# A fused adaptive-convolution and mixture-of-LoRA layer: the columns of the weight split 128, 484, 484 instead of 364, 366, 366

**Profiler page.** One profiled execution on the slowest core, in us unless ns is written; L12 is line 12 of the kernel. 1 busy time (PEld: TensorE's weight loads), 2 busy tenths in 40 slices (PEclk: granted clock), 3 DMA queues, 4 the chain that ended last, 5 costly groups with the idle time before them and its releaser, 6 DMA issues.

```text
span 243.0 us, 4137 instructions
## 1 busy us (share of the span) xinstructions
PE 237.2 (98%) x1384; PEld 231.3 (95%) x1384; DVE 176.8 (73%) x440; ACT 104.9 (43%) x229; POOL 9.1 (4%) x27
## 2 busy tenths in 40 slices
PE   7999999999999999999999999999999999999994
PEld 5899999989999999999999999999999999999993
DVE  1896848559999987886757865885758865885754
ACT  3858487756525334343054323343055223443120
POOL 4000014300000000000000000000000000000000
PEclk9999999999999999999999999999999999999999
DMA  6999937406260242048200770047200870055013
GB/s 168 398 403 315 409 115 256 186 9 252 113 232 3 93 138 119 0 142 261 117 0 0 260 260 0 0 154 255 109 3 0 273 246 0 1 162 185 3 55 118
DMA packets 12173, 35.31 MB, mean 145 GB/s; under 512 B 2560, under 2 KB 2944, under 8 KB 12160
## 3 DMA queue, kind: packets, MB, share of 16 engines
q1 hardware_dynamic: 12160, 35.15, 41.1%
HBM read 26.73 MB, written 8.39 MB: 145 GB/s over the span
## 4 chain that ended last, share of the span: by engine, by line
PE 81%; DVE 8%; DMA 6%; ACT 2%; issue 1%; DVEq 0%
PE z_ps L1345 8%; PE z_ps L1347 8%; PE z_ps L1346 8%; DMA w_nat<-wn_in 4%; PE z_ps L1322 3%; PE s_ps L1322 3%; PE s_ps L1346 3%; PE s_ps L1345 3%; PE z_ps L1321 3%; PE z_ps L1323 3%; PE s_ps L1321 3%; PE s_ps L1323 3%; PE s_ps L1347 3%; PE z_ps L1150 2%; PE z_ps L1151 2%; PE o_ps L1173 2%
## 5 line engine op out<-in xcount | busy, mean ns | idle before, releaser
L1150 PE MATMUL z_ps<-w_hi,xt_hi 128*128 128x366 f32 (+1 forms) x88 | 30.2, 344 | 0.0
L1151 PE MATMUL z_ps<-w_lo,xt_hi 128*128 128x366 f32 (+1 forms) x88 | 29.3, 333 | 0.0
L1152 PE MATMUL z_ps<-w_hi,xt_lo 128*128 128x366 f32 (+1 forms) x88 | 29.2, 332 | 0.0
L617 ACT ACTIVATE s_hi<-s_raw 128x512 fp32r<-128x512 f32 x24 | 15.0, 629 | 18.9 <-DVE s_raw L963 18.3
L967 DVE TENSOR_TENSOR s_lo<-s_raw,s_hi 128x512 fp32r<-128x512 f32 x24 | 16.1, 688 | 4.5 <-ACT s_hi L617 4.2
L613 ACT ACTIVATE z_hi<-z_ps 128x364 fp32r<-128x364 f32 (+1 forms) x12 | 5.7, 476 | 27.7 <-PE z_ps L1347 21.8
L1150 PEld LDWEIGHTS z_ps<-w_hi,xt_hi 128*128 128x128 f32 x88 | 16.9, 192 | 0.3 <-issue 0.2
L1151 PEld LDWEIGHTS z_ps<-w_lo,xt_hi 128*128 128x128 f32 x88 | 16.9, 192 | 0.2 <-issue 0.2
L1152 PEld LDWEIGHTS z_ps<-w_hi,xt_lo 128*128 128x128 f32 x88 | 16.8, 191 | 0.0
L1044 DVE TENSOR_TENSOR u<-u,z_ps 128x366 f32<-128x366 f32 x18 | 9.6, 533 | 9.5 <-PE z_ps L1347 9.5
L972 DVE TENSOR_TENSOR xt_lo<-xt_raw,xt_hi 128x1024 fp32r<-128x1024 f32 x11 | 13.4, 1221 | 3.6 <-ACT xt_hi L621 3.6
(11 more groups left out here) (233 smaller groups left out, 667.7 us busy)
## 6 DMA issues: line engine op xcount, KB each, us to landing
x_nat<-x_in SPq DMA_DIRECT2D x16, 512.0 KB, 4.5
xt_raw<-xt_in SPq DMA_DIRECT2D x14, 512.0 KB, 4.1
out<-out_sb SPq DMA_DIRECT2D x14, 512.0 KB, 2.9
w_nat<-wn_in SPq DMA_DIRECT2D x8, 512.0 KB, 5.7
w_raw<-wext_in SPq DMA_DIRECT2D x8, 366.0 KB, 8.9
w_raw<-wext_in SPq DMA_DIRECT2D x4, 364.0 KB, 5.9
xt_raw<-xt_in SPq DMA_DIRECT2D x4, 256.0 KB, 5.3
out<-out_sb SPq DMA_DIRECT2D x2, 329.0 KB, 2.6
```

Of the source, the lines that this page charges most:

```text
L617: nc.scalar.activation(s_hi[n][:, :], s_raw[n % 2 if n != 4 else 1][:, :], ACT.Copy).then_inc(s_hi_ready, 1)
L1150: nc.tensor.matmul(dst, hi, w_cols(w_hi, g, k), start=(k == 0), stop=False)
L1151: nc.tensor.matmul(dst, hi, w_cols(w_lo, g, k), start=False, stop=False)
L1152: last = nc.tensor.matmul(dst, lo, w_cols(w_hi, g, k), start=False, stop=(k == KC - 1))
```

**Timings so far.**

- time, median of 3 runs: 242.74 us (242.58 to 242.91)
- profiled execution, its own span: 243.0 us, 4137 instructions
- TensorE matmul, busy: 237.2 us (98%), 1384 instructions
- TensorE weight load, busy: 231.3 us (95%), 1384 instructions
- VectorE, busy: 176.8 us (73%)
- ScalarE, busy: 104.9 us (43%)
- DMA: 35.31 MB, mean 145 GB/s
- chain that ended last: PE 81%, DVE 8%, DMA 6%, ACT 2%

**Reference program.**

```python
h = gelu(cond @ W0 + b0); h = gelu(h @ W1 + b1)
att = softmax(h @ W2 + b2)                          # 32 x 8
agg_w = einsum('bk,koi->boi', att, weight)          # a 64x64 block for each sample
y = einsum('boi,bih->boh', agg_w, x) + (att @ bias_k)[:, :, None]
# y as 2048 tokens x 1024:
gate_probs = softmax(y @ gate_W.T)                  # 8 experts
weights, sel = top_k(gate_probs, 2); weights /= weights.sum()
w_dense = zeros.at[token, sel].add(weights)
h = einsum('td,erd->ter', y, A) * w_dense * 2.0     # rank 8 for each expert
out = x + y @ W_base.T + einsum('ter,eor->to', h, B)
```

**Patch.** The three column groups become 128, 484 and 484 columns wide, so the block products of the pairs are 484 wide and the plain group is 128 wide. The buffers that lie over others move to fit. In the beginning, tiles 0 and 1 both take groups 0 and 1 from each weight piece as it comes (`first_z`, with the high parts before the low part of the weight is there), tile 0 then takes group 2; the matmuls that kept TensorE occupied before the first product (`warm(4)`) are gone; the aggregate matmuls use two banks instead of four. Loads and the order of the splits on ScalarE and VectorE follow.

```diff
...
 REP = P // K
-AGG_BANK = 2
+AGG_BANK = 4
 GS = 160
-WB = 366
+WB = 484
 HK = 4
...
 G = 3
-WIDTH = [364, 366, 366]
-FIRST = [0, 364, 730]
+WIDTH = [128, 484, 484]
+FIRST = [0, 128, 612]
 NCOL = GZ + D
...
-        x_nat = over("x_nat", [P, 2, D], raw_at)
-        u2 = over("u2", [P, WB], raw_at + 8192)
-        lora2 = over("lora2", [P, 2, ER], raw_at + 11136)
+        u2 = over("u2", [P, WB], raw_at)
-        S_AT = {1: 5568, 2: 19328, 3: 9664, 4: 15232}
+        S_AT = {1: 7744, 3: 11840, 4: 17408, 2: 23232}
...
         GATE_STEPS = 13
-        Z_FIRST = [(0, 0), (1, 0), (0, 1), (0, 2), (1, 1), (1, 2)]
-        agg_banks = [o_ps[1], o_ps[2], t_ps, z_ps[2]]
+        Z_FIRST = [(0, 0), (1, 0), (0, 1), (1, 1), (0, 2), (1, 2)]
+        agg_banks = [t_ps, z_ps[2]]
         GG = 17
...
         def z_at(t, g):
-            return o_ps[0] if isinstance(t, int) and (t, g) == (0, 0) else z_ps[g]
+            return o_ps[g] if isinstance(t, int) and t == 0 else z_ps[g]
         def z_place(t, g):
...
             load_w(3)
+            load_w(4)
+            load_w(5)
             sp.dma_start(par[:, C_MLP:C_ALL], small[:, C_MLP:C_ALL]).then_inc(par_loaded, 16)
-            for n in range(PER_G, PIECES):
+            for n in range(PER_G + 2, PIECES):
                 load_w(n)
...
             load_xt(2, 0)
-            sp.wait_ge(w_lo_ready, PER_G)
-            sp.wait_ge(g_part_ready, 1)
             load_xn(0, 0)
...
                                      bias=par[:, at:at + 1]).then_inc(mlp_g, 1)
-            nc.scalar.preload_act_table(ACT.Exp)
             x1_high(0)
             w_high(1)
+            nc.scalar.preload_act_table(ACT.Exp)
+            x1_high(1)
             act.wait_ge(att_step, 1)
...
                                  accum_out=att_sum[:, 0:1]).then_inc(att_exped, 1)
-            x1_high(1)
-            for n in range(2, 2 * PER_G):
+            for n in range(2, PER_G + 3):
                 w_high(n)
             z_high(0, 0, first=True)
-            w_high(2 * PER_G)
+            w_high(PER_G + 3)
             for g in range(NG // AGG_BANK):
...
             block_high(0, 0, first=True)
-            for n in range(2 * PER_G + 1, PIECES):
+            for n in range(2 * PER_G, PIECES):
                 w_high(n)
...
             nc.scalar.activation(b_hi[:, :], out_sb[:, 0, :], ACT.Copy).then_inc(b_hi_ready, 1)
-
+            block_high(1, 1, first=True)
             z_high(0, 2, first=True)
+            lora_copy(0)
+            z_high(1, 0)
             x_high(1, 0, first=True)
-            z_high(1, 0)
+            z_high(1, 1)
             row_sum(0)
-            lora_copy(0)
-            block_high(1, 1, first=True)
             row_sum(1)
-            z_high(1, 1)
             row_sum(2)
...
             x_low(1, 0)
+            w_low(1)
             dve.wait_ge(mlp_mm, 3)
...
                                     negate=True).then_inc(att_step, 1)
-            w_low(1)
             x0_high(1)
...
             x_low(1, 1)
+            w_low(2)
+            w_low(3)
             dve.wait_ge(att_exped, 1)
...
                                     att_inv[:, 0:1], None, ALU.mult).then_inc(att_step, 1)
-            w_low(2)
-            w_low(3)
+            w_low(4)
             dve.wait_ge(att_mm, 1)
...
                                         ALU.mult).then_inc(diag_ready, 1)
+            w_low(PER_G + 1)
             nc.vector.tensor_reduce(g_part[:, :],
...
                                     AX.X, ALU.add).then_inc(g_part_ready, 1)
-            for n in range(PER_G, 2 * PER_G):
-                w_low(n)
+            w_low(PER_G + 2)
             dve.wait_ge(bias_mm, 1)
...
             z_low(0, 0)
+            w_low(PER_G + 3)
             w_low(2 * PER_G)
...
         def _(pe):
-            def z_group(t, parity, g, chunks=range(KC), by_piece=False, bank_free=False):
+            def z_group(t, parity, g, chunks=range(KC), bank_free=False):
                 if not bank_free:
...
                 for k in chunks:
-                    if by_piece and k % PC == 0:
-
-                        pe.wait_ge(w_lo_ready, PER_G * g + k // PC + 1)
                     hi = xt_hi[:, parity, k * P:(k + 1) * P]
...
             warm(2)
+
+            def first_z(t, g, q):
+
+                n = PER_G * g + q
+                dst = z_at(t, g)[:, 0:WIDTH[g]]
+                pe.wait_ge(x01_lo_ready, 1 + t + 2 * (q // 2))
+                if n == 0:
+                    pe.wait_ge(w0_hi_ready, 1)
+                else:
+                    pe.wait_ge(w_hi_ready, n)
+                for k in range(PC * q, PC * (q + 1)):
+                    nc.tensor.matmul(dst, xt_hi[:, t, k * P:(k + 1) * P], w_cols(w_hi, g, k),
+                                     start=(k == 0), stop=False)
+                    nc.tensor.matmul(dst, xt_lo[:, t, k * P:(k + 1) * P], w_cols(w_hi, g, k), start=False, stop=False)
+                pe.wait_ge(w_lo_ready, n + 1)
+                for k in range(PC * q, PC * (q + 1)):
+                    last = nc.tensor.matmul(dst, xt_hi[:, t, k * P:(k + 1) * P], w_cols(w_lo, g, k),
+                                            start=False, stop=(k == KC - 1))
+                if q == PER_G - 1:
+                    last.then_inc(z_done, 1)
+
+            first_z(0, 0, 0)
+            first_z(1, 0, 0)
             pe.wait_ge(mlp_g, 2)
...
                              start=False, stop=True).then_inc(mlp_mm, 1)
-            warm(4)
-
-            def first_z(t, q):
-                pe.wait_ge(x01_lo_ready, 1 + t + 2 * (q // 2))
-                z_group(t, t, 0, chunks=range(PC * q, PC * (q + 1)), by_piece=True, bank_free=True)
-
-            first_z(0, 0)
-            first_z(1, 0)
-            first_z(0, 1)
+            for q in range(1, PER_G):
+                first_z(0, 0, q)
+                first_z(1, 0, q)
             pe.wait_ge(att_step, 3)
...
                              ident32[:, :], start=True, stop=True).then_inc(att_mm, 1)
-            first_z(1, 1)
-            first_z(0, 2)
-            first_z(1, 2)
-            first_z(0, 3)
+            for q in range(2):
+                first_z(0, 1, q)
+                first_z(1, 1, q)
             pe.wait_ge(att_step, 4)
...
                              start=True, stop=True).then_inc(bias_mm, 1)
-            first_z(1, 3)
-
-
             pe.wait_ge(diag_ready, 2)
...
                     mm.then_inc(agg_mm, 1)
-            z_group(0, 0, 1, by_piece=True, bank_free=True)
+            for q in range(2, PER_G):
+                first_z(0, 1, q)
+                first_z(1, 1, q)
             pe.wait_ge(bias_ready, 2)
...
             o_group(0, 0, 0, bank_free=True)
-            z_group(0, 0, 2, by_piece=True, bank_free=True)
-            o_group(0, 0, 1, bank_free=True)
-
-            z_group(1, 1, 1, chunks=range(KC - 2))
+            for q in range(PER_G):
+                first_z(0, 2, q)
             pe.wait_ge(ident_ready, 1)
             transpose_lora(0)
-            z_group(1, 1, 1, chunks=range(KC - 2, KC), bank_free=True)
+            pe.wait_ge(z_lo_ready, 2)
+            o_group(0, 0, 1, bank_free=True)
+            z_group(1, 1, 2, chunks=range(PC), bank_free=True)
+            pe.wait_ge(z_lo_ready, 3)
             o_group(0, 0, 2, bank_free=True)
...
             lora_groups(0)
-            z_group(1, 1, 2, chunks=range(PC))
+            z_group(1, 1, 2, chunks=range(PC, 2 * PC), bank_free=True)
             o_group(1, 1, 0)
-            z_group(1, 1, 2, chunks=range(PC, KC), bank_free=True)
+            z_group(1, 1, 2, chunks=range(2 * PC, KC), bank_free=True)
             o_group(1, 1, 1)
...
-    nc = bacc.Bacc("TRN2", target_bir_lowering=False, num_devices=1)
+    nc = bacc.Bacc("TRN2", target_bir_lowering=False, num_devices=1, dynamic_dma_scratch_size=1024)
```

More of the change, by code:

```diff
@@ L100, in build @@
         w_raw = sb("w_raw", [P, KC * NCOL])
-        x_nat = over("x_nat", [P, 2, D], raw_at)
-        u2 = over("u2", [P, WB], raw_at + 8192)
-        u3 = over("u3", [P, WB], raw_at + 9664)
-        lora2 = over("lora2", [P, 2, ER], raw_at + 11136)
+        u2 = over("u2", [P, WB], raw_at)
+        u3 = over("u3", [P, WB], raw_at + 1952)
         late_at = raw_at + 4 * KC * WIDTH[0]
@@ L111, in build @@
         zl_hi = over("zl_hi", [P, WB], late_at + S_AT[1], F32R)
-        zl_lo = over("zl_lo", [P, WB], late_at + S_AT[1] + 1472, F32R)
-        small_at = late_at + 13760
+        zl_lo = over("zl_lo", [P, WB], late_at + S_AT[1] + 1952, F32R)
+        small_at = late_at + 15936
         zg = over("zg", [P, 2, GZ], small_at)
@@ L122, in build @@
         weight2 = over("weight2", [P, 2, 2], small_at + 1344)
+        lora2 = over("lora2", [P, 2, ER], late_at + 21504)
+        split2 = over("split2", [P, 2, 2, ER], late_at + 22016, F32R)
         w_hi = sb("w_hi", [P, KC * NCOL], F32R)
@@ L126, in build @@
         w_nat = sb("w_nat", [P, NAT, D])
+        r_diag = sb("r_diag", [P, KC, P])
         w_sum = over("w_sum", [P, D], nat_at + 8192)
```

(3 more changed lines are left out.)

**Forecast.** TensorE was taken to bound the kernel from about 12 us on. From 242.7 us, pairs +11.5, first four tiles +5, new waits +2 and the beginning -2 gave 259.2 us; predicted 259 us, range 253 to 265.

**Outcome.** New time over old: 1.1317, so slower.

The kernel took 275.42 us (median of 4 runs, 273.54 to 275.96) against 242.82 us: 32.6 us slower, a ratio of 1.1317 (95% interval 1.1274 to 1.1359). The profiled execution of after took 275.06 us, with a span of 273.3 us.

A forecast was written before the change was run, and what follows sets the result against it.

The forecast's parts named there:

- TensorE pays 0.11 us for 128 columns: Narrow matmuls on TensorE: each takes 0.11 us, not 0.068, as it is too short to hide its weight load.
- the widths cost 1.9 us a pair and 1.25 us a tile: TensorE's matmul spacings at the new widths: +11.5 us for six pairs, +5 us for the first four tiles.
- the beginning gives back 2 us: Start of the kernel: smaller first pieces start the first product 1 to 2 us earlier than 8.95 us; -2 us.
- a new wait costs each of five pairs 0.4 us: Between a pair's last product and first mixing product, TensorE's 2.6 us of narrow matmuls undercut VectorE's 3 us; +2 us.
- The way to the other side: Long narrow streams on TensorE hide their loads, 0.068 us a matmul: sum falls 18.6 us, to 240.6 us; faster 0.07.

**Why the prediction was wrong.**

The main cause of the outcome is the width of the narrow group. A 128-column matmul takes 0.111 us, as long as its weight load allows, where 364 columns took 0.167; each of the others, at 484 columns, takes 0.22 us instead of 0.167. Put into the kernel before by themselves, the widths 128, 484, 484 cost 28.1 us (270.9 against 242.8 us), while 256, 420, 420 cost nothing (242.4 us). Of the 28.1 us, 18.0 are the price of the spacings at full clock; the rest goes with a wait of 2.0 us and with stretches at half the clock. The rebuilt beginning with the old widths cost 4.5 us (247.3 us). The direction and this mechanism were forecast; the size was not: 259 us was forecast, in a range of 253 to 265, and 275.4 us measured. The forecast added 16.5 us and the two profiles differ by 30.3; of the 13.8 us between them, 7.0 are in the beginning, 5.3 in waits and falls of the clock and 1.5 in the price of the widths.

**That TensorE pays 0.11 us for 128 columns** was read from two transposes of the kernel before, and held for whole streams. Halving the narrow products of the pairs to 64 columns left the spacing and the period of a pair (29.66 us) where they were. The loads start 0.11 us apart even where a narrow matmul behind a wide one is followed after 0.06 us; so the pace is that of the loads. The Trainium skill (TensorE: Matmul & The Clock Gate, Back-to-back issue gap) gives about 81 ns for 128 columns and about 131 ns for 512. The traces here, with fp32r operands, do not agree: they show 111 ns for 128 and 219 ns for 484, and they decide.

**That the widths cost 1.9 us a pair and 1.25 us a tile** came near: 2.44 and 0.84 us were measured, in stretches without waits and at a granted clock of 1.00, 18.0 us in all against 16.5. The term that was mis-sized is the spacing of 484 columns, put at 0.216 us as if the gap behind the columns were fixed; it was 0.2195, as the time goes nearly with the columns (0.456 ns each at 366, 0.454 at 484). For 104 matmuls a pair that is 0.36 us.

**That the beginning gives back 2 us** failed, and with the largest error. The first product did start 2.6 us earlier, but the whole narrow stream ran at half rate, 0.213 us a matmul, and so did the wide products behind it until 20.9 us, where the kernel before had come to full rate at 12. Against the 0.111 us that the same matmuls take later, 48 of them lose 4.9 us. With two tiles' price taken off, the beginning was 5.0 us behind. The step that failed is a term put at nothing: the prediction had taken the rise at 12 us as given, from a beginning of wide matmuls, and had priced the narrow ones at full rate from the start. The rebuilding itself was not what cost this: the widths alone, with the beginning of before, came to tile 2 another 0.7 us later. That the narrow stream holds the rate down rests on comparing kernels, one profiled execution of each: all five with 128-column products in the beginning rose at 21 to 27 us, the three with 256 or 364 columns at 11 to 12 us, whichever the order of the beginning was. Adding eight wide matmuls among the narrow ones did not bring it up earlier, so why it comes so late, and how to mend it, stays open. The page prints a granted clock of 1.00 for this stretch, but the trace's records of the clock begin only with the rise (21.1 us, and 12.2 in the kernel before); ahead of it the spacings show the lower rate.

**That a new wait costs each of five pairs 0.4 us** failed as put: between the pairs TensorE waited hardly 0.1 us. The waits came once each, elsewhere: 1.6 us in tile 2, where a copy on ScalarE stood behind a row sum that waited for its load, and 2.0 us in the first pair, where VectorE made the low parts of a weight sum (2.2 us) ahead of the two that TensorE needed. The second came with the widths alone too, the first only with both changes together. Behind each, the granted clock fell to half for some 3.4 us, and the 484-column matmuls followed one another after 0.40 us instead of 0.22. Reordering the two engines took both waits and both falls away and saved 5.4 us (270.0 us), so a wait here cost more than its length. A wait of this length is not enough by itself: at 256, 420, 420 TensorE waited 1.8 us in the same place of the first pair, and with the rebuilt beginning at the old widths 1.9 us, and the granted clock stayed at 1.00 behind both.

**The way to the other side**, narrow matmuls that take 0.068 us in long streams, did not occur: only the first narrow matmul behind a wide one was followed after 0.06 us. The range was too narrow because it held errors of the spacings only, and no change of the clock.

**What to carry to other kernels.**

Before columns are moved from one group to another, price each width by the spacing of starts in the trace and not by its columns: below some width a matmul with a load of its own costs that load, and columns taken from it there save nothing, while they cost their full price where they go. Here that floor lies at 0.11 us, about what 256 columns take, so a narrow group of 256 was worth as much as one of 364, and one of 128 was pure loss. And ask of every stretch that is made of narrow matmuls, or given a new wait, at which rate the work behind it will run.

**What the runs showed of the hardware.**

- With fp32r operands and a new load of weights for each, matmuls follow one another after 0.11 us with 64 or 128 columns, 0.117 with 256, 0.167 with 366, 0.19 with 420 and 0.22 with 484.
- A stream of 128-column matmuls in the beginning ran at 0.213 us a matmul, the rate of the lower level of the clock (1.2 GHz), from 6.4 to 17.8 us without coming up; the same stream later, behind wide ones, kept 0.111 us for its 2.7 us. With 64 columns the rate fell, in some pairs, right behind such a stream (at 179.2 us of the kernel that left out half of the narrow columns) though TensorE had hardly waited.
- At 128, 484, 484 a single wait of 1.6 to 2.0 us, with a narrow stream before the first of them, was followed by a granted clock of 0.5 for 3.4 us. At 256, 420, 420 and 364, 366, 366, single waits of 1.8 and 1.9 us were followed by none.
